# A fused four-layer transformer kernel: steps moved and added in the common order of its engines

## The chip, the cores and the metric

The kernel runs as one program on one core of a Trainium2 chip. What counts is the device time of that core in microseconds, from several runs of each kernel on the same chip. The core has five engines with a queue of instructions each: TensorE (PE: matrix products, and PEld: loads of their weights), VectorE (DVE), ScalarE (ACT), GpSimd (POOL), and SyncE (SP), which here only issues DMAs. They wait for each other on semaphores.

## What is computed

Four transformer blocks on x of shape (4, 512, 128) in float32, conditioned on a vector (4, 128) and on 77 context tokens; 16 heads of width 8. The layers 0, 2 and 3 have full self-attention over 512 tokens, layer 1 has attention in windows of 64. The cross-attention of layer 1 keeps the 16 largest scores of the 77. Layer 0, in short:

```python
c_proj = jax.nn.silu(c) @ W_mod + b_mod
shift_a, scale_a, gate_a, shift_m, scale_m, gate_m = jnp.split(c_proj, 6, axis=-1)
x_norm = modulate(_ln(x), shift_a, scale_a)
q, k, v = jnp.split(x_norm @ W_qkv + b_qkv, 3, axis=-1)
...
x = x + gate_a[:, None] * (attn_out @ W_proj + b_proj)
q_c = _ln(x) @ W_qc + b_qc
k_c, v_c = jnp.split(_ln(context) @ W_kvc + b_kvc, 2, axis=-1)
...
x = x + c_attn_out @ W_cproj + b_cproj
h = jax.nn.gelu(modulate(_ln(x), shift_m, scale_m) @ W_mlp1 + b_mlp1)
x = x + gate_m[:, None] * (h @ W_mlp2 + b_mlp2)
```

## The kernel before

The 16 pairs of layer and batch (`SEQ`) go through five streams, each a generator on each engine:

- H (head, layers 0, 2, 3): the norm ahead of self-attention, queries and keys, split into bfloat16 parts and sent through DRAM into stacks, and the values.
- Y (ahead): for the full layers the scores whose maxima are needed (y0 to y31, L728, with VectorE's maxima at L1588 and L1591) and the transposed maxima (mT, L736); for layer 1 its norm, queries, keys and values.
- A (attention): for the full layers 32 score steps st (L820, with mask L825 in layer 3), ScalarE's exponentials (L1084) and the products of P and V (pv, L837); for layer 1 window maxima (wm, L752), window scores and products.
- R (rest): the gate's products (L966) from condB, keys and values of the context (kv, L971 to L975) from ctxb, the output projection of self-attention (transposes ot at L851, tokens `on` at L1672, transposes at L658, product L863, addition to x at L1689), the norm ahead of the cross-attention (statistics L1637 and L1640, GpSimd's root L1312 and L1314, normalised x L1645, transposes L665 by `turn_z`, affine L1475), q (L981), then for the full layers eight steps cm (scores for the maxima, L883, with VectorE's maxima at L1613), cT, and five steps with cs (scores, L924, exponentials L1152) and co (products, L913, copied to oec by ScalarE at L1043); for layer 1 the top-k attention.
- M (end): the output projection of the cross-attention (its first transposes ot0 at L851 read oec), the last norm, the hidden layer (m1, L998), its activation, and the last product m2 (L1011) with VectorE's addition to x (`residual`).

A body of `bodies()` runs M on pair n-1, R on n, A on n+1, Y on n+2 and H on n+3; it is called body n here, with n from 0. Each stream yields once for each of its steps, on each engine alike. `places` gives each stream's steps positions between 0 and 1 in the body, `order_of` sorts them (ties in the order M, R, A, H, Y), and `run` walks every engine's program through this one order. So an engine meets the steps of all streams in the same order, and a wait in one step holds up all later steps of that engine. The lists `r_uses`, `m_uses` and so on must name as many steps as the generators have yields, and `plan` hands out the PSUM banks from them: a ring "S" of three banks, a ring "P" of two pairs of banks, and one bank "O". A bank is given out again in this order, and the taker waits until its last reader is done. SyncE has a loop of its own over the bodies.

```python
def spread(n, lo, hi):
    return [lo + (hi - lo) * k / n for k in range(n)]
```

With this, R has 22 steps in a full layer and 29 in layer 1, evenly from 0 to 1; A and Y have 33 each in a full layer, from 0.05 to 0.86 and from 0 to 0.93.

At the head of each body, VectorE's R step copies the condition to condB (L1758) and the context to ctxb (L1760); TensorE's R step waits for that (`batch_set`) and does gate and kv at once. In `norm_T`, TensorE has one empty step before `turn_z`. In the last steps of R, ScalarE does the exponentials of cs and after them the copy of co.

Of the kernel before, what the change touches and what calls it, by code (L numbers as in the profile page):

```python
# [15 lines left out]
P = 128  # L16
B, N, C = 4, 512, 128
H, HD = 16, 8
LC = 77
HG = 4  # L20
# [110 lines left out]
def scores_at(i):  # L131

    return [j for j in ((0, 1) if i == 0 else (i + 1,)) if j < G * TT]
# [8 lines left out]
def r_uses(l, b):  # L142

    yield [("S", ("gate",)), ("S", ("kv",))]
    yield from out_proj_uses()
    yield []
    yield [("S", ("nT",))]
    yield [("S", ("q",))]
    if l == 1:
        for i in range(G * TT + TAIL + 1):  # L150
# [6 lines left out]
    else:  # L157
        yield from ([("P", ("cm", i))] for i in range(2 * TT))
        yield [("S", ("cT", i)) for i in range(2)]
        for r in range(HG + 1):  # L160
            yield (([("S", ("co", r // 2 - 1))] if r in (2, 4) else []) +
                   ([("P", ("cs", r, p)) for p in range(2)] if r < HG else []))


def m_uses(l, b):
# [9 lines left out]
    yield [("S", ("m2",))]  # L175

# [31 lines left out]
def places(which, lb, others):  # L208
# [6 lines left out]
    if which == "M":  # L215
        if lb[0] != 1:
            return spread(n, 0.0, 0.42)
        base = spread(n - 4, 0.0, 0.42)
        first = n - 4 - 5
        return sorted(base + [at + 0.012 for at in base[first:first + 4]])  # L220
# [53 lines left out]
def build(nc, a, out):  # L274
    ctx = ExitStack()
    with ctx:
# [332 lines left out]
        def _(pe):  # L609
# [258 lines left out]
            def norm_T(which, l, b, ready, src):  # L868
                yield
                turn_z((which, l, b, "nT"), l, b, ready, 0, src)  # L870
# [3 lines left out]
            def rest(l, b):  # L874
                def cross_attention():
# [29 lines left out]
                    for r in range(HG + 1):  # L905
                        if r in (2, 4):
                            key = ("R", l, b, "co", r // 2 - 1)
# [21 lines left out]
                def topk_attention():  # L929
                    for i in range(G * TT + TAIL + 1):  # L930
# [37 lines left out]
                mm.then_inc(*filled(*key))  # L968
                key = ("R", l, b, "kv")
# [17 lines left out]
            def end(l, b):  # L987
                yield from out_proj("M", l, b, 1, oec, ("R", l, b, "to" if l == 1 else "co", 1), wcproj[:, :],
                                    by_steps if l == 1 else by_heads, mon, moT)
                yield  # L990
# [23 lines left out]
                yield  # L1014

# [5 lines left out]
        def _(act):  # L1021
# [75 lines left out]
            def rest(l, b):  # L1097
                for _ in range(1 + 4 + 3):
                    yield
                if l == 1:  # L1100
                    for i in range(G * TT + TAIL + 1):
# [29 lines left out]
                else:  # L1131
# [11 lines left out]
                    for r in range(HG + 1):  # L1143
                        if r < HG:
                            if r == 2:
                                act.wait_ge(*is_full("R", l, b, "co", 0))
# [7 lines left out]
                        if r == 2 and before(l, b):  # L1154
                            act.wait_ge(*is_full("M", *before(l, b), "ot", TT // 2 - 1))
                        if r in (2, 4):
                            k = r // 2 - 1
                            copy(oec[:, k * N:(k + 1) * N], ("R", l, b, "co", k))
                        yield

            def end(l, b):
# [17 lines left out]
                yield  # L1179

# [4 lines left out]
        def _(pool):  # L1185
# [72 lines left out]
            def rest(l, b):  # L1258
# [35 lines left out]
                add_bias(l, b, 0, xbias)  # L1294
                pool.wait_ge(*is_read("R", l, b, "kv"))
# [670 lines left out]
```

## Time and profile before

| | before |
|---|---|
| median of 3 runs | 1863.61 us (1862.02 to 1863.94) |
| profiled execution, its own time | 1863.14 us |
| its span, first to last instruction | 1861.1 us |
| mean granted clock of TensorE, as a share | 0.862 |
| TensorE busy | 1496.5 us, 80% |
| VectorE busy | 1206.5 us, 65% |
| ScalarE busy | 780.6 us, 42% |
| GpSimd busy | 317.5 us, 17% |

The chain of work that ended last spends 51% of the span on TensorE, 28% on VectorE and 13% on ScalarE. Busy time is the sum of the instructions' durations; TensorE's are modelled at their ends. A wait is the idle time of an engine right before an instruction, put down to the instruction that released it. The granted clock is 1.0 at 2.4 GHz and 0.5 at 1.2 GHz. The starts of the bodies can be read off the copy at L1760: 157.8, 253.1, 351.9, 441.6 (layer 0), 533.2, 638.2, 746.3, 886.2 (layer 1), 1023.2, 1129.5, 1237.2, 1344.9 (layer 2), 1459.7, 1575.6, 1684.3 and 1775.6 us (layer 3).

### The profile page before, as it was taken

To read this page: it belongs to the slowest core of one execution; us is meant where nothing else is said; L and a number is where in the kernel's file an instruction comes from. 1 tells how busy PE (TensorE), PEld (TensorE's weight loads), DVE (VectorE), ACT (ScalarE), POOL (GpSimd) and SP (SyncE) were. 2 spreads that over 40 slices of the span, in tenths; PEclk is the share of its full clock that TensorE was granted. 3 is DMA by queue.
4 is the path that set the end of the run, shared out by engine and by line. 5 is a ranking of instruction groups with operands and counts; after the bars stand their busy time and mean duration, and the time that the engine had idled before them with its cause. 6 is when DMAs were issued, how large, how long until landed. Compare 5 with 4: busy or idle time off the path is not lost.

```text
span 1861.1 us, 25833 instructions
## 1 busy us (share of the span) xinstructions
PE 1496.5 (80%) x9244; PEld 638.0 (34%) x9278; DVE 1206.5 (65%) x4079; ACT 780.6 (42%) x940; POOL 317.5 (17%) x397
## 2 busy tenths in 40 slices
PE   4877988887877777777778887888889898998976
PEld 3112232333434444343333323333332332323243
DVE  5978766534247788889798777667567665664141
ACT  0053545463224334143454553545444344455513
POOL 2001111112121323212212111021212102101020
PEclk8588889898888788687896997989999898999987
DMA  6102010000000001001002010020100102000000
GB/s 215 51 3 54 18 37 1 3 1 1 10 1 28 1 1 42 11 1 52 3 1 53 33 33 21 1 54 1 54 1 17 38 1 54 1 1 9 6 6 6
DMA packets 23367, 42.93 MB, mean 23 GB/s; under 512 B 5883, under 2 KB 16187, under 8 KB 22856
## 3 DMA queue, kind: packets, MB, share of 16 engines
q1 hardware_dynamic: 22664, 36.17, 7.1%
q10 hardware_dynamic: 576, 5.11, 0.7%
q8 instruction: 75, 1.23, 0.3%
q14 instruction: 52, 0.43, 0.1%
HBM read 30.18 MB, written 11.08 MB: 22 GB/s over the span
## 4 chain that ended last, share of the span: by engine, by line
PE 51%; DVE 28%; ACT 13%; issue 5%; POOL 1%; DMA 1%; SPq 1%; DVEq 0%; ACTq 0%; POOLq 0%
DVE mx L1591 7%; PE ps L837 7%; ACT ptc L1152 5%; PE ps L820 4%; PE ps L1011 4%; PE ps L728 4%; PE ps L998 3%; PE ps L825 3%; PE ps L913 3%; PE ps L924 2%; ACT pt L1084 2%; DVE ps L1588 2%; PE ps L851 2%; PE ps L665 2%; PE ps L678 2%
## 5 line engine op out<-in xcount | busy, mean ns | idle before, releaser
L1084 ACT ACTIVATE pt<-ps 128x1024 f32<-128x1024 f32 x384 | 386.7, 1023 | 433.7 <-PE ps L820 263.4
L1591 DVE TENSOR_REDUCE mx<-ps 128x1 f32<-128x512 f32 x512 | 322.1, 681 | 84.0 <-PE ps L728 82.4
L728 PE MATMUL ps<-kstack,qstack 48*128 48x512 bf16 x768 | 230.2, 442 | 48.3 <-DVE mx L1591 25.1
L1588 DVE CUSTOM_DVE_ANT_0 ps<-ps,smask 128x512 f32<-128x512 f32 x256 | 171.5, 713 | 76.9 <-PE ps L728 76.5
L837 PE MATMUL ps<-pt,vs 128*18 128x512 f32 x1536 | 216.2, 637 | 0.4 <-ACT pt L1084 0.4
L820 PE MATMUL ps<-qstack,kstack 51*128 51x512 bf16 x768 | 170.2, 412 | 43.2 <-ACT pt L1084 14.2
L728 PEld LDWEIGHTS ps<-kstack,qstack 48*128 48x128 bf16 x768 | 52.3, 95 | 266.1 <-issue 127.8
L1613 DVE TENSOR_REDUCE cmx<-ps 128x8 f32<-128x616 f32 x96 | 75.9, 795 | 76.5 <-PE ps L889 38.1
L1661 DVE RECIPROCAL mrden<-ps 128x32 f32<-128x32 f32 x32 | 11.3, 354 | 144.0 <-PE ps L851 144.0
L1689 DVE TENSOR_TENSOR x<-ps,x 128x512 f32<-128x512 f32 x48 | 33.1, 690 | 108.2 <-PE ps L1011 82.4
L924 PE MATMUL ps<-e,kwide 64*77 64x512 f32 x384 | 93.4, 604 | 3.8 <-ACT ptc L1152 2.4
L998 PE MATMUL ps<-gact,w 128*128 128x512 f32 x160 | 89.2, 687 | 7.2 <-ACT pt L1084 2.8
L820 PEld LDWEIGHTS ps<-qstack,kstack 51*128 51x128 bf16 x768 | 38.3, 96 | 160.5 <-issue 60.2
L1326 POOL TENSOR_TENSOR e<-late,top 128x308 f32<-128x308 f32 x64 | 45.1, 705 | 272.5 <-DVE top L1718 272.5
L1152 ACT ACTIVATE ptc<-ps,kbias 77x1024 f32<-77x1024 f32 x64 | 67.6, 1105 | 50.4 <-PE ps L924 50.4
L883 PE MATMUL ps<-kwide,qT 32*128 32x308 f32 x384 | 73.6, 471 | 8.3 <-ACT gact L1175 6.3
L1175 ACT ACTIVATE gact<-ps,cols 128x512 f32<-128x512 f32 x48 | 30.4, 684 | 110.9 <-PE ps L998 110.8
L825 PE MATMUL ps<-smask,identb 128*128 128x512 bf16 x222 | 71.5, 391 | 6.2 <-issue 6.2
L1011 PE MATMUL ps<-wm,gact 128*128 128x128 f32 x512 | 67.7, 296 | 5.4 <-issue 5.3
L1043 ACT ACTIVATE late<-ps 128x308 f32<-128x308 f32 x64 | 27.4, 428 | 106.0 <-PE ps L934 87.9
L943 PE MATMUL ps<-ident,e 128*77 128x128 f32 x256 | 48.2, 320 | 29.2 <-DVE e L1741 28.8
L1011 PEld LDWEIGHTS ps<-wm,gact 128*128 128x128 f32 x512 | 65.0, 210 | 18.6 <-issue 10.9
(244 smaller groups left out, 2426.0 us busy)
## 6 DMA issues: line engine op xcount, KB each, us to landing
qk_parts<-split SPq DMA_DIRECT2D x72, 128.0 KB, 2.4
qstack<-qk_parts SPq DMA_DIRECT2D x48, 96.0 KB
kstack<-qk_parts SPq DMA_DIRECT2D x48, 96.0 KB
qstack<-qk_parts SPq DMA_DIRECT2D x48, 64.0 KB
kstack<-qk_parts SPq DMA_DIRECT2D x48, 64.0 KB
w<-in_w ACTq DMA_DIRECT2D x1, 1856.0 KB, 10.1
w<-in_w ACTq DMA_DIRECT2D x1, 1728.0 KB, 14.0
qstack<-qk_parts SPq DMA_DIRECT2D x48, 32.0 KB
```

Source lines behind the costliest of these rows:

```text
L728: pe.matmul(take(*key)[:, :], qstack[r:r + STACK_Q, j * N + t * P:j * N + (t + 1) * P], kstack[r:r + STACK_Q, j * N:(j + 1) * N], start=Tr ...
L820: mm = pe.matmul(pair[:, u * N:(u + 1) * N], kstack[r:r + STACK, col_ + kt * P:col_ + (kt + 1) * P], qstack[r:r + STACK, col_:col_ + N], s ...
L825: mm = pe.matmul(pair[:, u * N:(u + 1) * N], identb[:, :], smask[:, (TT + kt) * N:(TT + kt + 1) * N], start=False, stop=True)
L837: mm = pe.matmul(ob[o_r:o_r + VS, :], head_values(vs, (u * 2 + half) * HG + g, kt), pt[:, o_p:o_p + N], start=j % (2 * TT) == 0, stop=j % ...
L924: mm = pe.matmul(pair[0:LC, u * N:(u + 1) * N], kmax[p][half, r * LC:(r + 1) * LC], qmax[p][half, :], start=True, stop=True)
L998: mm = pe.matmul(pair[:, u * N:(u + 1) * N], wcol(l, "m1", chunk), moT, start=True, stop=True)
L1011: mm = pe.matmul(bank[:, t * C:(t + 1) * C], gact[:, c * N + t * P:c * N + (t + 1) * P], wm2[:, c * C:(c + 1) * C], start=c == 0, stop=c == 3)
L1084: act.activation(pt[:, o_p:o_p + 2 * N], bank_of(*key)[:, :], ACT.Exp, scale=SCALE)\
L1152: act.activation(ptc[0:LC, o_p:o_p + 2 * N], bank_of(*key)[0:LC, :], ACT.Exp, scale=SCALE, bias=by).then_inc(*emptied(*key))
L1588: dve.tensor_tensor_reduce(bank[:, :], bank[:, :], smask[:, t * N:(t + 1) * N], 1.0, TAKEN, ALU.add, ALU.max, m1).then_inc(*emptied(*key))
L1591: dve.tensor_reduce(m1, bank[:, :], AX_X, ALU.max).then_inc(*emptied(*key))
L1613: return dve.tensor_reduce(dst.rearrange("q (u h) -> q u h", u=2), s4.rearrange("q u (h k) -> q u h k", h=HG), AX_X, ALU.max)
```

## The change

In R, gate and kv become two steps, and the norm has two empty steps of TensorE before its transposes where it had one: VectorE normalises in the second of them, and its wait for the transposes comes a step later. In M, the same number stays, as one `yield` is moved into `norm_T`. In the full layers, an empty step goes ahead of each step with a co, and ScalarE copies co before the exponentials of the step rather than after. The top-k attention gets a first step that only does the first scores. In layer 1, M's last addition gets a step of its own after m2. R has 26 steps in a full layer (22 before) and 32 in layer 1 (29 before). M's positions begin at 0.02 or 0.03, behind R's gate step at 0. The copies to condB and ctxb for the next pair are made in the q step of R (`set_batch`), only for the first pair at the head. The diff, with one line around each change:

```diff
@@ -130,7 +130,7 @@
-    return [j for j in ((0, 1) if i == 0 else (i + 1,)) if j < G * TT]
+    return [i + 1] if i + 1 < G * TT else []
@@ -141,13 +141,15 @@
-    yield [("S", ("gate",)), ("S", ("kv",))]
+    yield [("S", ("gate",))]
+    yield [("S", ("kv",))]
     yield from out_proj_uses()
+    yield []
     yield []
...
     if l == 1:
-        for i in range(G * TT + TAIL + 1):
+        for i in range(-1, G * TT + TAIL + 1):
             fills = [("S", ("ts", j)) for j in scores_at(i)]
@@ -158,6 +160,8 @@
         for r in range(HG + 1):
+            if r in (2, 4):
+                yield []
             yield (([("S", ("co", r // 2 - 1))] if r in (2, 4) else []) +
@@ -173,6 +177,8 @@
     yield [("S", ("m2",))]
+    if l == 1:
+        yield []
@@ -214,10 +220,9 @@
         if lb[0] != 1:
-            return spread(n, 0.0, 0.42)
-        base = spread(n - 4, 0.0, 0.42)
-        first = n - 4 - 5
-        return sorted(base + [at + 0.012 for at in base[first:first + 4]])
+            return spread(n, 0.02, 0.43)
+        base = spread(n - 5, 0.03, 0.44)
+        return sorted(base + [at + 0.012 for at in base[-5:]])
     if which == "Y":
@@ -867,6 +872,7 @@
                 yield
+                yield
                 turn_z((which, l, b, "nT"), l, b, ready, 0, src)
@@ -904,6 +910,7 @@
                         if r in (2, 4):
+                            yield
                             key = ("R", l, b, "co", r // 2 - 1)
@@ -927,7 +934,7 @@
                 def topk_attention():
-                    for i in range(G * TT + TAIL + 1):
+                    for i in range(-1, G * TT + TAIL + 1):
                         for j in scores_at(i):
@@ -966,6 +973,7 @@
                 mm.then_inc(*filled(*key))
+                yield
                 key = ("R", l, b, "kv")
@@ -987,7 +995,6 @@
                                     by_steps if l == 1 else by_heads, mon, moT)
-                yield
                 yield from norm_T("M", l, b, mz_ready, mon)
@@ -1012,6 +1019,8 @@
                 yield
+                if l == 1:
+                    yield
@@ -1095,10 +1104,10 @@
             def rest(l, b):
-                for _ in range(1 + 4 + 3):
+                for _ in range(2 + 4 + 4):
                     yield
                 if l == 1:
-                    for i in range(G * TT + TAIL + 1):
+                    for i in range(-1, G * TT + TAIL + 1):
                         for j in scores_at(i):
@@ -1141,9 +1150,14 @@
                     for r in range(HG + 1):
+                        if r in (2, 4):
+                            yield
+                        if r == 2 and before(l, b):
+                            act.wait_ge(*is_full("M", *before(l, b), "ot", TT // 2 - 1))
+                        if r in (2, 4):
+                            k = r // 2 - 1
+                            copy(oec[:, k * N:(k + 1) * N], ("R", l, b, "co", k))
                         if r < HG:
-                            if r == 2:
-                                act.wait_ge(*is_full("R", l, b, "co", 0))
                             for p in range(2):
@@ -1151,11 +1165,6 @@
                                                scale=SCALE, bias=by).then_inc(*emptied(*key))
-                        if r == 2 and before(l, b):
-                            act.wait_ge(*is_full("M", *before(l, b), "ot", TT // 2 - 1))
-                        if r in (2, 4):
-                            k = r // 2 - 1
-                            copy(oec[:, k * N:(k + 1) * N], ("R", l, b, "co", k))
                         yield
@@ -1177,6 +1186,8 @@
                 yield
+                if l == 1:
+                    yield
@@ -1292,6 +1303,7 @@
                 add_bias(l, b, 0, xbias)
+                yield
                 pool.wait_ge(*is_read("R", l, b, "kv"))
@@ -1315,7 +1327,9 @@
                 yield
+                yield
                 if l == 1:
+                    yield
                     for i in range(G * TT + TAIL + 1):
@@ -1331,7 +1345,7 @@
                 else:
-                    for i in range(2 * TT + 1 + HG + 1):
+                    for i in range(2 * TT + 1 + HG + 3):
                         if i == 2 * TT:
@@ -1349,7 +1363,7 @@
                 yield
-                for _ in range((8 if l == 1 else 2) + 1):
+                for _ in range(10 if l == 1 else 3):
                     yield
@@ -1644,8 +1658,7 @@
                                       rstd_[:, t:t + 1], ALU.subtract, ALU.mult).then_inc(z_.sem, 1)
-                if which == "M":
-                    yield
+                yield
                 key = (which, l, b, "nT")
@@ -1690,6 +1703,13 @@
+            def set_batch(l, b):
+
+                src = condT if l == 3 else scondT
+                dve.tensor_copy(condB[:, :], src[:, b:b + 1].broadcast_to([P, P]))
+                src = zctxT if l == 0 else ctxT
+                dve.tensor_copy(ctxb[:, :], src[:, b * LC:(b + 1) * LC]).then_inc(batch_set.sem, 1)
+
             def rest(l, b):
@@ -1705,6 +1725,7 @@
                     marked = None
+                    yield
                     for i in range(G * TT + TAIL + 1):
@@ -1754,10 +1775,8 @@
                     dve.wait_ge(smask_set, 1)
-                src = condT if l == 3 else scondT
-                dve.tensor_copy(condB[:, :], src[:, b:b + 1].broadcast_to([P, P]))
-                src = zctxT if l == 0 else ctxT
-                dve.tensor_copy(ctxb[:, :], src[:, b * LC:(b + 1) * LC]).then_inc(batch_set.sem, 1)
+                if (l, b) == SEQ[0]:
+                    set_batch(l, b)
@@ -1772,6 +1791,7 @@
                 ins.then_inc(*emptied(*key))
+                yield
@@ -1812,6 +1832,8 @@
                 dve.wait_ge(*is_full(*key))
+                if before(l, b, -1):
+                    set_batch(*before(l, b, -1))
                 if l == 3:
@@ -1828,7 +1850,7 @@
                         yield
-                    for _ in range(1 + HG + 1):
+                    for _ in range(1 + HG + 3):
                         yield
@@ -1851,6 +1873,8 @@
                                                  in1=gc, op0=ALU.add, op1=ALU.mult).then_inc(*emptied(*key))
+                    yield
+                if l == 1:
                     yield
```

## Rows read from the trace of the kernel before

**Rows 1.** The page, part 1: busy us, share of the span, instructions.

```profile
PE 1496.5 (80%) x9244; PEld 638.0 (34%) x9278; DVE 1206.5 (65%) x4079; ACT 780.6 (42%) x940; POOL 317.5 (17%) x397
```


**Rows 2.** Sums by stretch, bodies 6 and 10: window, its us, busy by engine, clock, DMA.

```profile
746.00:886.00 140.00, 106.26 (x720) 58.09 (x720) 123.02 (x553) 40.80 (x72) 27.06 (x34) 0.76 0.07 20
...
1237.00:1345.00 108.00, 90.32 (x536) 35.56 (x536) 74.56 (x219) 51.56 (x54) 19.20 (x24) 0.91 0.08 24
```


**Rows 3.** Waits of TensorE, whole span: us in total, times, longest us.

```profile
PE ps L665 <- DVE on L1645: 39.6, 14, 6.1
...
PE ps L966 <- DVE ctxb L1760: 20.6, 15, 3.5
PE ps L913 <- ACT ptc L1152: 20.1, 16, 1.5
...
PE ps L851 <- ACT oec L1043: 11.4, 16, 0.7
PE ps L820 <- DVE cmx L1613: 10.2, 14, 0.9
PE ps L684 <- ACT oec L1043: 9.9, 6, 1.7
...
PE ps L728 <- DVE vc L1799: 7.2, 4, 2.4
...
PE ps L728 <- DVE vc L1808: 6.2, 4, 2.1
```


**Rows 4.** Timeline, end of body 10: start us, us, instruction, [idle before, releaser].

```profile
1335.49 1.16 PE L684 MATMUL ps<-w,yhT 128*128 128x128 f32 x8 [1.68 <-ACT oec L1043]
...
1340.40 1.91 PE L913 MATMUL ps<-ptc,vc 77*18 77x512 f32 x16 [1.45 <-ACT ptc L1152]
...
1342.37 0.60 ACT L1043 ACTIVATE oec<-ps 128x512 f32<-128x512 f32 x1 [2.11 <-PE ps L913]
...
1343.03 0.91 PE L851 MATMUL ps<-by_heads,oec 128*128 128x128 f32 x4 [0.71 <-ACT oec L1043]
1343.97 0.36 DVE L1661 RECIPROCAL mrden<-ps 128x32 f32<-128x32 f32 x1 [4.14 <-PE ps L851]
...
1344.90 0.20 DVE L1760 COPY ctxb<-ctxT 128x77 f32<-128x77 f32 x1
...
1345.15 1.65 PE L966 MATMUL ps<-w,condB 128*128 128x128 f32 x6 [1.22 <-DVE ctxb L1760]
...
1346.84 0.56 DVE L1773 TENSOR_TENSOR gate<-ps,rows 128x384 f32<-128x384 f32 x1 [1.74 <-PE ps L966]
...
1348.12 0.60 PE L728 MATMUL ps<-kstack,qstack 48*128 48x512 bf16 x2
1348.23 0.30 DVE L1782 TENSOR_SCALAR kcT<-ps,cols 128x77 f32<-128x77 f32 x1 [0.83 <-PE ps L975]
...
1350.17 0.68 DVE L1588 CUSTOM_DVE_ANT_0 ps<-ps,smask 128x512 f32<-128x512 f32 x1
1350.31 1.27 PE L728 MATMUL ps<-kstack,qstack 48*128 48x512 bf16 x2 [1.59 <-DVE vc L1799]
```


**Rows 5.** Timeline around the first norm, bodies 5 and 10.

```profile
658.04 2.05 DVE L1645 TENSOR_SCALAR on<-x,mv,rstd 128x128 f32<-128x128 f32 x4 [0.48 <-POOL rstd L1314]
...
1265.98 1.01 PE L665 MATMUL ps<-ident,on 128*128 128x128 f32 x4 [1.85 <-DVE on L1645]
...
1267.24 1.98 PE L998 MATMUL ps<-gact,w 128*128 128x512 f32 x4
```


**Rows 6.** Waits of TensorE in the stretches of body 5, then body 6.

```profile
PE ps L665 <- DVE on L1645: 6.1, 1, 6.1
...
PE ps L665 <- DVE on L1645: 4.0, 1, 4.0
```


**Rows 7.** Sums by stretch, start of body 11: columns as in rows 2.

```profile
1343.00:1357.00 14.00, 10.74 (x41) 5.59 (x43) 9.12 (x31) 1.02 (x1) 3.98 (x6) 0.51 0.01 2
1357.00:1371.00 14.00, 13.29 (x86) 4.99 (x85) 11.23 (x36) 6.72 (x7) 1.27 (x2) 1.00 0.00 1
```


## The prediction, made before the change was run

> **What bounds the kernel now.** I read the page first. TensorE is busy 80% of the span, VectorE 65%, ScalarE 42%, GpSimd 17% [rows 1]. All engines walk through one common order of steps, each in order, so what counts is where TensorE stands still at the head of its queue. The sums by stretch [rows 2] cut the span at the starts of bodies (body n is the one in which stream R works on the n-th pair of layer and batch, counted from 0; body 10 runs from 1237 to 1345 us). A full body such as 10 keeps TensorE busy for 90.32 of 108 us and VectorE for 74.56, so TensorE sets it and some 17 us are gaps. In body 6, of layer 1, VectorE is busy 123.02 of 140 us: there VectorE sets the pace and a filled gap of TensorE buys little.
>
> The waits of TensorE over the whole span [rows 3] price the gaps. Six kinds stand at places where the diff adds or moves a step: transposes of the first norm (L665) for the normalised x in `on`, 39.6 us in 14 waits; the gate products (L966) for ctxb, 20.6 in 15; the cross products (L913) for ptc, 20.1 in 16; M's first transposes (L851) for oec, 11.4 in 16; the scores behind kv (L728) for vc, 7.2 + 6.2 in 8; the values (L684) for oec, 9.9 in 6. Together 115.0 us. The timeline across a body's end [rows 4] shows them in a row: values 1.68, cross products 1.45, oec 0.71, ctxb 1.22, vc 1.59, that is 6.65 us within 17.
>
> **The change, part by part.** *First norm.* In R, VectorE's z and TensorE's transposes of it were one step; now TensorE has an empty step there. By the positions in `places`, a full body has between the two a score step of A with a product of P and V, one or two more steps of Y and A, and M's first hidden product. That last one alone (L998) is 1.98 us of work, against a wait of 1.85 [rows 5]; so all of the wait goes. In layer 1, body 5 has one such wait of 6.1 us and body 6 one of 4.0 [rows 6]: mean 5.05, times 4 bodies is 20, which leaves 20 for the ten others. Of those I keep 17 (the last body has little to fill with). In layer 1 TensorE waits because VectorE works through two statistics and two normalisations at a stretch; only VectorE's own idle time can be won, 0.48 us right before its z, which itself takes 2.05 [rows 5]. Window work of TensorE now lies between M's normalisation and R's, so I take a third, 6.5. Term: 23.5; bounds 17 and 39.6.
>
> *Condition set ahead.* The copies to condB and ctxb (0.20 each [rows 4]) leave the head of the body for the q step of the body before. The 1.22 at L966 goes in all 15; where VectorE paces, some returns: 18, bounds 10 and 20.6. The copies now stand between "q is full" and qT, so the release of q comes 0.4 us later and the first cm waits on that: between 0 (a step of Y and one of A lie between) and 0.4 x 15 = 6. I take 6.
>
> *Cross products.* With the empty steps cs3 moves ahead of the values and of mT, and both stand between cs3 and the second co; the values alone are 1.16 us of work against 1.45 of wait [rows 4]. Bodies 2, 3, 14 and 15 have fewer such steps: 15 of 20.1. ScalarE now copies oec before the two exponentials of its step instead of after, so the S bank that the values take is free when they come: 9 of 9.9. The copy of 0.60 us [rows 4] in front delays exponentials if it has to wait for co; but the product of cs2 follows co and takes longer than the copy, so that costs nothing; if ScalarE paced there, it would be 0.60 x 16 = 10.
>
> *Gate, then M, then keys.* Gate (1.65) and the scores y0 (0.60) now stand between the last co and M's first transposes, which wait for a copy of 0.60 [rows 4]: 11 of 11.4. kv comes after y1, and its bank is asked for again not by the next score but by M's second transposes. To follow this queue: VectorE has gate 0.56, y0 (two maxima of 0.68 as at 1350.17, some 0.8 each with what follows it), M's first tokens (0.9, from 1343.97 to 1344.90 with the first copy), y1, then kv, 1348.23 to 1350.17 or 1.9 us [rows 4]. Begun 1.9 us after TensorE's gate, it is through with kv at about 8.5. TensorE, held by the banks of y0 and of M's first transposes, comes to M's second ones at about 8.3. So the wait for vc nearly goes, but where the queue is fuller it stays: 7 of 13.4, and a new wait there of 0.4 x 15 = 6 is set against it. GpSimd's keys come a step later, and q later still; its wait for kv holds up only M's roots and additions behind it. SP's loops are untouched.
>
> *Last addition, top-k start.* The extra step of layer 1 puts VectorE's wait for m2 behind another step; it frees VectorE, and TensorE does not wait on it: 0. Score 0 of the top-k gets its own step, and R's top-k starts at 10/32 of the body instead of 8/29, 0.037 x 108 = 4 us later. In four bodies that costs between 0 and 16; I take 0, since VectorE has other work until then. The four activations of M's gate fall closer together; ScalarE is busy 40.80 of 140 us [rows 2], so that is worth nothing.
>
> **The sum.** 23.5 + 18 + 15 + 9 + 11 + 7 = 83.5, less 6 and 6, is 71.5 us. The profiled execution took 1863.14 us, 2.0 over its span and 0.5 under the median, so 1863.1 - 71.5 = 1791.6, that is **1792 us**.
>
> **The rivals.**
> *The clock comes back too.* At the start of body 11 the granted clock is 0.51, the lower level (1.2 GHz), for 14 us, and 1.00 in the next 14 [rows 7]. It fell right after the row of waits that the change fills. In that stretch VectorE is busy 9.12 of 14 us, so at most 4.9 less the 2.8 already counted (1.22 + 1.59), 2.1 us, can be won: 12 full bodies make 25, giving 1767. [...]
>
> *VectorE takes over at the head of the body.* The queue worked out above ends within 0.2 us of TensorE's. If it binds, the terms 18, 11 and 7 are lost: 71.5 - 36 = 35.5, giving 1828. For it: after the gate VectorE idles just once, 0.83 us [rows 4], before it has caught up. Against: before that it idled 4.14 and 1.74 [rows 4].
>
> *Slower: the P ring.* cm, cs, A's scores and M's hidden products share two pairs of banks. R has 26 steps where there were 22, so a score of A may meet a cm pair whose maximum is not read yet; now that is 10.2 us in 14 waits, the longest 0.9 [rows 3], one or two a body. Were all 8 cm steps of 12 bodies to wait 0.9, it would be 86 us against 71.5 won: 1878. It decides from 71.5 / 12 = 6.0 us of new waits a full body. Against it: the order still has a Y and an A step between most cm steps.
>
> *It does not bite.* If another chain (R's own, of norm, q, cm, cs, co) sets each body, the waits merely move along it: 1863, within a few us.
>
> **How the numbers follow.** Forecast 0.58, clock 0.14, VectorE 0.14, P ring 0.09, no effect 0.05; the forecast is the likeliest. The range takes in the first three: the clock case with 15 us more of the bounds above gives 1752, and the VectorE case with its 6, 10 and 6 us of possible costs gives 1850. About 0.2%, or 4 us, is what a measurement can tell from no change. Faster 0.58 + 0.14 + 0.14 = 0.86, same 0.05, slower 0.09.
>
> **What the profile would show.** L665 waits for `on` under 20 us in all, in layer 1 alone; L966 none for ctxb; L913 for ptc under 6; L684 for oec none; L851 for oec near 0, with some for vc instead; VectorE's 4.14 before M's first reciprocal shorter. Full bodies of about 102 us in place of 108; a higher clock at their starts if the first rival holds. What would make it wrong: full bodies as long as now with the waits of L820 and L883 for cmx grown; layer-1 bodies longer because the top-k starts later; or long waits of VectorE turned into new waits of TensorE at the head of the body.

## The result, and the profile after

| | before | after |
|---|---|---|
| median, us | 1862.8 (1861.5 to 1863.9, 4 runs) | 1808.8 (1807.8 to 1810.3, 4 runs) |
| ratio, 95% interval | | 0.9709 (0.9694 to 0.9723) |
| span of the profiled execution, us | 1861.1 | 1805.7 |
| mean granted clock | 0.862 | 0.868 |

The change makes the kernel 54 us faster; the forecast was 71.5, and the time lies in the range. The page of after, part 1, against [rows 1]:

```profile
PE 1497.1 (83%) x9278; PEld 621.2 (34%) x9278; DVE 1204.4 (67%) x4079; ACT 770.5 (43%) x930; POOL 317.3 (18%) x397
```

TensorE is busy as long as before, 1497.1 against 1496.5 us (34 matmul records of before are missing, so a few us more), while the span is 55.4 us shorter. So the whole gain is standing time of TensorE. Where it went, by the length of the bodies from one gate step to the next (body 15 to the end of the span), in us:

| R's layer (bodies) | before | after | difference |
|---|---|---|---|
| 0 (0 to 3) | 375.4 | 352.4 | -23.0 |
| 1 (4 to 7) | 490.0 | 492.0 | +2.0 |
| 2 (8 to 11) | 436.6 | 425.3 | -11.3 |
| 3 (12 to 15) | 401.1 | 377.2 | -23.9 |

Full bodies became shorter, by up to 10 us in layer 3; only body 8 grew, from 106.4 to 109.0. Layer 1 gained nothing: bodies 4 and 7 lost 6.5 and 4.0 us, but body 5 grew from 108.1 to 112.3 and body 6 from 139.9 to 148.2. The sums by stretch of after, bodies 6, 10 and 12 and the start of 12 (columns as in [rows 2]):

```profile
722.00:870.00 148.00, 112.50 (x724) 60.28 (x720) 122.19 (x551) 37.16 (x69) 27.12 (x34) 0.72 0.08 19
...
1216.00:1321.00 105.00, 94.06 (x544) 34.30 (x536) 75.14 (x218) 51.65 (x54) 19.19 (x24) 0.87 0.09 24
...
1428.00:1534.00 106.00, 101.24 (x608) 35.52 (x600) 74.46 (x218) 52.23 (x54) 20.21 (x24) 0.97 0.09 26
...
1428.00:1442.00 14.00, 12.29 (x60) 5.22 (x52) 11.33 (x37) 3.67 (x4) 4.14 (x6) 0.76 0.10 23
```

And the same two stretches of body 12 in the trace of before:

```profile
1460.00:1576.00 116.00, 103.24 (x592) 37.27 (x601) 74.54 (x216) 52.00 (x54) 20.25 (x24) 0.93 0.09 22
...
1459.00:1473.00 14.00, 11.06 (x48) 5.87 (x50) 10.31 (x35) 2.05 (x2) 4.15 (x6) 0.63 0.00 1
```

In body 12 TensorE stood 12.8 of 116 us and now stands 4.8 of 106, and its granted clock at the start rose from 0.63 to 0.76. The first 14 us of each of the bodies 9 to 13 show the same: 0.50, 0.62, 0.57, 0.63 and 0.62 before, and 0.64, 0.71, 0.76, 0.76 and 0.76 now. Over the whole of body 10 the clock went the other way all the same, 0.91 [rows 2] to 0.87.

The waits of TensorE in after, whole span (columns as in [rows 3]; L670 is the old L665, L825 the old L820, L856 the old L851, L920 the old L913):

```profile
PE ps L950 <- DVE e L1762: 35.0, 22, 3.0
PE ps L670 <- DVE yz L1512: 30.9, 14, 4.6
PE ps L733 <- DVE mx L1605: 27.8, 51, 1.9
PE ps L825 <- DMA qstack<-m_parts: 19.8, 10, 4.0
...
PE ps L670 <- DVE gact L1659: 11.1, 7, 4.0
PE ps L825 <- DVE cmx L1627: 9.1, 14, 0.9
PE ps L920 <- ACT ptc L1166: 8.0, 8, 1.3
...
PE ps L889 <- DVE cmx L1627: 6.9, 10, 0.9
...
PE ps L670 <- DVE on L1659: 6.4, 3, 3.8
...
PE ps L856 <- DVE gate L1792: 4.3, 5, 2.7
...
PE ps L856 <- DVE vc L1819: 3.3, 2, 2.2
```

And the ones of them in before that [rows 3] does not have:

```profile
PE ps L943 <- DVE e L1741: 28.8, 21, 2.7
...
PE ps L665 <- DVE yz L1498: 22.3, 14, 5.3
...
PE ps L665 <- DVE gact L1645: 7.0, 3, 4.0
...
PE ps L820 <- DMA qstack<-m_parts: 5.7, 2, 3.5
...
PE ps L883 <- DVE cmx L1613: 1.3, 3, 0.9
```

Nearly every wait that was aimed at is gone: `on` 39.6 to 6.4, ctxb 20.6 to none, ptc at the cross products 20.1 to 8.0, oec and vc to a few us. Had each been worth its length, it would be some 95 us. Others grew: in layer 1 the top-k's (L943) for e by 6.2, Y's norm (yz) by 8.6, the norm's transposes behind gact by 4.1, the cm scores by 5.6, and the first scores of A for a DMA, the transposed maxima, by 14.1. The timeline of TensorE at the start of body 12 shows this last one:

```profile
1426.14 0.60 PE L741 MATMUL ps<-ident,mx 128*16 128x128 f32 x4
1426.67 1.91 PE L920 MATMUL ps<-ptc,vc 77*18 77x512 f32 x16
...
1428.51 0.94 PE L973 MATMUL ps<-w,condB 128*128 128x128 f32 x6
...
1429.38 0.39 PE L733 MATMUL ps<-kstack,qstack 48*128 48x512 bf16 x2
...
1430.18 0.63 PE L856 MATMUL ps<-by_heads,oec 128*128 128x128 f32 x4 [0.42 <-DVE gate L1792]
...
1432.14 0.45 PE L979 MATMUL ps<-ctxb,w 128*128 128x77 f32 x2 [0.35 <-DVE gact L1685]
...
1433.87 0.61 PE L825 MATMUL ps<-qstack,kstack 51*128 51x512 bf16 x2 [0.65 <-DMA qstack<-m_parts]
```

At this place the trace of before has waits of 1.45, 0.71, 1.22 and 1.35 us, much as in [rows 4] one body earlier; the longest now are 0.42, 0.35 and 0.65. The six gate products take 0.94 us where they took 1.65.

### The profile page after: what moved, and what is told of

Read it like the earlier page. It is cut to its first block, busy times and chain, and to the rows that moved or that the text cites. A ratio compares the mean times of both kernels' runs of the same rounds, so it can differ in the third digit from the quotient of the medians.

```text
span 1805.7 us, 25844 instructions
## 1 busy us (share of the span) xinstructions
PE 1497.1 (83%) x9278; PEld 621.2 (34%) x9278; DVE 1204.4 (67%) x4079; ACT 770.5 (43%) x930; POOL 317.3 (18%) x397
## 4 chain that ended last, share of the span: by engine, by line
PE 52%; DVE 29%; ACT 7%; issue 6%; DMA 3%; SPq 2%; POOL 1%; DVEq 0%; ACTq 0%; POOLq 0%
PE ps L842 8%; DVE mx L1605 7%; PE ps L1005 4%; PE ps L825 4%; PE ps L1018 4%; PE ps L931 3%; PE ps L733 3%; PE ps L830 3%; PE ps L889 3%; DVE ps L1602 3%; ACT ptc L1166 3%; PE ps L683 2%; DVE cmx L1627 2%; PE ps L856 2%; PE ps L868 2%
## 5 line engine op out<-in xcount | busy, mean ns | idle before, releaser
L825 PE MATMUL ps<-qstack,kstack 51*128 51x512 bf16 x768 | 170.2, 417 | 43.7 <-DMA qstack<-m_parts 19.8
L825 PEld LDWEIGHTS ps<-qstack,kstack 51*128 51x128 bf16 x768 | 38.4, 96 | 146.8 <-issue 51.6
L889 PE MATMUL ps<-kwide,qT 32*128 32x308 f32 x384 | 78.3, 496 | 8.7 <-DVE cmx L1627 6.9
L830 PE MATMUL ps<-smask,identb 128*128 128x512 bf16 x256 | 80.8, 399 | 0.0
L1266 POOL TENSOR_TENSOR x<-x,bias 128x512 f32<-128x512 f32 x48 | 61.5, 1281 | 28.7 <-DVE gact L1659 27.5
L1018 PEld LDWEIGHTS ps<-wm,gact 128*128 128x128 f32 x512 | 61.3, 200 | 12.7 <-issue 12.6
## 6 DMA issues: line engine op xcount, KB each, us to landing
w<-in_w ACTq DMA_DIRECT2D x1, 1856.0 KB, 10.2
```

The source lines that it names most:

```text
L825: mm = pe.matmul(pair[:, u * N:(u + 1) * N], kstack[r:r + STACK, col_ + kt * P:col_ + (kt + 1) * P], qstack[r:r + STACK, col_:col_ + N], s ...
L830: mm = pe.matmul(pair[:, u * N:(u + 1) * N], identb[:, :], smask[:, (TT + kt) * N:(TT + kt + 1) * N], start=False, stop=True)
L889: mm = pe.matmul(pair[:, u * N:u * N + HG * LC], qT[group(g), t * P:(t + 1) * P], kblk[group(g), :], start=True, stop=not masked)
L1018: mm = pe.matmul(bank[:, t * C:(t + 1) * C], gact[:, c * N + t * P:c * N + (t + 1) * P], wm2[:, c * C:(c + 1) * C], start=c == 0, stop=c == 3)
```

## The experiments

All times are ratios to the kernel before, run on the same chip, with the 95% interval; 0.001 is 1.9 us. First five parts of the change were undone one at a time; then some were undone together, and some done alone on the kernel before. The step of M's last addition was never undone by itself, and the top-k's first step only together with the norm's.

**1. The condition set at the head again.**

```diff
-                if (l, b) == SEQ[0]:
-                    set_batch(l, b)
+                set_batch(l, b)
...
-                if before(l, b, -1):
-                    set_batch(*before(l, b, -1))
```

> The changed kernel with the copies to condB and ctxb back at the head of every body; all else as changed. My theory (a wait of TensorE at the head is paid in full wherever TensorE sets the body): the 1.2 us at the gate products come back in 15 bodies, less the 0.4 us that q's release no longer loses, so 1808.8 + 12 to 18, about 1823. Rival (VectorE's queue at the head binds anyway): within 4 us of 1809.

Measured 0.9700 (0.9685 to 0.9714), the same as after. Setting the condition ahead is worth nothing here. The waits of TensorE in this kernel:

```profile
PE ps L825 <- DMA qstack<-m_parts: 12.4, 5, 4.3
...
PE ps L973 <- DVE ctxb L1711: 10.1, 8, 3.5
```

A wait for ctxb of 10.1 us is back, and 7.4 us of the wait for the maxima are gone: TensorE now waits for the one in the shadow of the other.

**2. R's first norm with one empty step again** (in R, all layers; the diff for TensorE, the same on the other engines and in `r_uses`):

```diff
-                yield
+                if which == "M":
+                    yield
                 turn_z((which, l, b, "nT"), l, b, ready, 0, src)
```

> The changed kernel with R's first norm back to one empty step (25 and 31 steps in R); M's norm and all else as changed. My theory: the waits of TensorE for on come back, 1.3 to 1.8 us in each full body and some more around, but in layer 1, where the empty step only pushed R later, bodies 5 and 6 get shorter again. About +15 in the full layers and -5 in layer 1: 1819. Rival (the norm's step is worth its whole 33 us of lost waits everywhere): 1840. Other rival (all of the loss in layer 1 is this step's): bodies 5 and 6 back to 108 and 140 us, 1809 or less.

Measured 0.9775 (0.9758 to 0.9793): 12 us slower than after. The norm's step counts, for half of what I gave it. Bodies 5 and 6 did not get shorter, as I had expected: they take 262.9 us together, and 260.5 in after.

**3. The cross products without their empty steps, ScalarE in its old order.**

```diff
         for r in range(HG + 1):
-            if r in (2, 4):
-                yield []
...
-                        if r in (2, 4):
-                            k = r // 2 - 1
-                            copy(oec[:, k * N:(k + 1) * N], ("R", l, b, "co", k))
                         if r < HG:
+                            if r == 2:
+                                act.wait_ge(*is_full("R", l, b, "co", 0))
```

> The changed kernel without the empty steps ahead of the co steps, and with ScalarE's copy of co behind the exponentials again; all else as changed. My theory: waits of 1.4 us for ptc in 12 bodies and 1.7 for oec at the values in 6 come back, about +24: 1833. If the clock at the body's start hangs on these two waits, layer 3 shows it: its granted clock falls from 0.97 to 0.94 and the time goes to 1840. Rival (the waits merely moved along R's chain): within 4 us of 1809.

Measured 0.9652 (0.9630 to 0.9674): not slower, and faster if anything: by the ratio 11 us, by the medians (1803.2 and 1808.8) 6. Its waits of TensorE:

```profile
PE ps L917 <- ACT ptc L1158: 20.0, 16, 1.5
...
PE ps L823 <- DMA qstack<-m_parts: 7.0, 2, 3.6
```

The whole wait for ptc is back, 20.0 us as in [rows 3]; but the wait for the maxima falls from 19.8 to 7.0. The empty steps had moved the maxima's transposes (mT) behind the scores of cs3: in before they start 8.7 us ahead of the gate step of body 11 (at 1336.48), in after 2.4 us ahead of that of body 12 (at 1426.14). With them moved the maxima's trip through DRAM. SyncE's two issues around the head of body 11 in before, whose gate step is at 1345.15 [rows 4]:

```profile
1339.86 0.31 SPq L566 DMA_DIRECT2D m_parts<-split  x1
...
1341.75 0.57 SPq L570 DMA_DIRECT2D qstack<-m_parts  x2
```

and of body 12 in after, gate step at 1428.51:

```profile
1429.52 0.31 SPq L571 DMA_DIRECT2D m_parts<-split  x1
1431.24 0.57 SPq L575 DMA_DIRECT2D qstack<-m_parts  x2
```

The maxima left 5.3 us ahead of the body's start; now they leave 1.0 us behind it. The same holds for all bodies from 9 to 13 (5.0 to 7.8 us ahead, now 1.0 to 1.2 behind). In experiment 3 they leave 2.3 to 2.7 us ahead, so the cross products' steps make up about half of the shift; the rest comes with the other parts.

The clock at the start did fall, as the expectation had it: over the first 14 us of bodies 11 and 12 from 0.76 and 0.76 to 0.53 and 0.64, and over the whole of body 12 from 0.97 to 0.95. The kernel is not slower for it.

**4. Gate and keys in one step again.**

```diff
-    yield [("S", ("gate",))]
-    yield [("S", ("kv",))]
+    yield [("S", ("gate",)), ("S", ("kv",))]
```

> The changed kernel with gate and kv in one step again, at position 0; M still begins at 0.02. My theory: kv at the head fills the wait for oec as well as the scores do, and the wait for vc comes back at the scores behind it (13 us in all before): +6 to +10, 1817. Rival (the split is what frees the head): +20 and more.

Measured 0.9739 (0.9723 to 0.9755): 6 us slower than after. The wait for vc moves to M's transposes, 15.1 us in two groups, where after has 3.3:

```profile
PE ps L855 <- DVE vc L1824: 9.3, 5, 2.3
...
PE ps L855 <- DVE vc L1815: 5.8, 3, 2.2
```

**5. M at its old positions.**

```diff
-            return spread(n, 0.02, 0.43)
-        base = spread(n - 5, 0.03, 0.44)
+            return spread(n, 0.0, 0.42)
+        base = spread(n - 5, 0.0, 0.42)
```

> The changed kernel with M's positions as before, from 0.0 (M's transposes again ahead of R's gate); all steps as changed. Undoing the four other parts one by one gave back 1.5, 15, -6 and 8 us, far less than the 54 of the whole. My theory: the order gate, y0, M at the head is worth 0.7 us of the wait for oec and some of the copy's cover, 15 bodies, and the clock at the head: +12, 1821. Rival (the parts cover each other at the head, so this one too is nearly free to undo): within 4 us of 1809. Other rival (this part carries the missing 35 us): 1840 or more.

Measured 0.9749 (0.9734 to 0.9764): 7.5 us slower than after. M stands ahead of the gate again, and its 0.7 us for oec is back in all 16 bodies. VectorE again waits long for M's transposes before its first reciprocal, 121.5 us over the span (144.0 in before, 24.9 in after), yet no wait for ctxb comes with it, as here the copies were made in the body before. The one wait of TensorE:

```profile
PE ps L856 <- ACT oec L1052: 11.4, 16, 0.7
```

**6. A later, to hide the maxima's trip.**

```diff
-        return [-0.01] + spread(n - 1, 0.05, 0.86) if lb[0] == 1 else spread(n, 0.05, 0.86)
+        return [-0.01] + spread(n - 1, 0.05, 0.86) if lb[0] == 1 else spread(n, 0.075, 0.875)
```

> The changed kernel with the positions of A in the full layers from 0.075 to 0.875 instead of 0.05 to 0.86; all else as changed. The changed kernel has a new wait that the kernel before hardly had: A's first scores (L825) for the DMA of the transposed maxima, 19.9 us in 10 waits against 5.7 in 2. My theory: the change brought A's first step nearer to mT of the body before, and the round trip through DRAM now sets the head; with A 2.5 us later most of the 16 us outside the prologue go: 1809 - 8 to 15, about 1798. Rival (another wait takes their place, or A's later end meets the co steps): within 4 us of 1809, or slower.

Measured 0.9859 (0.9834 to 0.9883): 28 us slower than after. The cure does not work. Its waits of TensorE, of which after has 30.9 for yz, 19.8 for the maxima and a single one of 1.2 us for the keys' stack:

```profile
PE ps L670 <- DVE yz L1512: 41.1, 15, 4.6
...
PE ps L825 <- DMA qstack<-m_parts: 11.5, 6, 3.7
PE ps L733 <- DMA kstack<-qk_parts: 10.6, 8, 2.0
```

The maxima's wait falls by 8 us, and Y's scores wait as much longer for their stacks, which SyncE loads only when the attention that used them two pairs back is done. More waits grew: those for yz by 10.2, those for vc at M's transposes by 7.1. In all, the profiled execution is 24.1 us longer than that of after: TensorE stands 13.7 us longer and is busy 10.4 us longer (1507.5 us), at a mean granted clock of 0.857 where after has 0.868. Why the clock is lower is not settled.

**7. Layer 1 as before: one empty step in its norm, its top-k starting with two scores.** The rest as in after; the positions follow from the number of steps.

```diff
-    return [i + 1] if i + 1 < G * TT else []
+    return [j for j in ((0, 1) if i == 0 else (i + 1,)) if j < G * TT]
...
-    yield []
+    if l != 1:
+        yield []
     yield [("S", ("nT",))]
     if l == 1:
-        for i in range(-1, G * TT + TAIL + 1):
+        for i in range(G * TT + TAIL + 1):
```

> The changed kernel with layer 1 alone back to one empty step in R's first norm and to a top-k that begins with the first two scores in one step (30 steps instead of 32 in R). Bodies 5 and 6 are 4.2 and 8.3 us longer in the changed kernel. My theory: they are longer because the top-k begins 5 to 9 us later into a body whose end it sets; with both steps gone they go back to some 108 and 141 us, and bodies 4 and 7 stay: 1809 - 10 = 1799. Rival (the two bodies are longer because of M's later and denser steps and the lower clock of 0.80 and 0.72): within 4 us of 1809.

Measured 0.9631 (0.9608 to 0.9653), median 1795.4 us: 14.5 us faster than after; of the versions with the reference's result only experiment 9 is as fast. Its sums by stretch, bodies 5 and 6:

```profile
607.00:716.00 109.00, 80.76 (x674) 52.19 (x671) 87.63 (x500) 41.43 (x74) 32.49 (x37) 0.85 0.06 17
716.00:860.00 144.00, 105.71 (x721) 57.14 (x721) 121.77 (x551) 42.36 (x74) 27.06 (x34) 0.75 0.08 21
```

Body 5 is at 108.4 us again (112.3 in after), body 6 at 144.0 (148.2); that is 8.1 of the 12.7 us by which its profiled execution is shorter. And this though the waits for `on` are back:

```profile
PE ps L826 <- DMA qstack<-m_parts: 22.4, 11, 3.8
PE ps L671 <- DVE on L1661: 20.6, 6, 5.2
```

**8. The norm's empty step alone, on the kernel before.**

```diff
                 yield
+                yield
                 turn_z((which, l, b, "nT"), l, b, ready, 0, src)
```

> The kernel before with the empty step of R's first norm alone (23 and 30 steps in R); nothing else of the change. The undo runs gave 15 us for this part. My theory (its waits are TensorE's own and it works by itself): 1865 - 15 to 20, about 1847. Rival (it only pays together with the split at the head, since each alone leaves the next wait): over 1858.

Measured 0.9919 (0.9892 to 0.9945): 15 us. The waits of TensorE in the same run:

```profile
PE ps L729 <- DVE mx L1593: 34.8, 56, 1.9
...
PE ps L729 <- DVE mx L1590: 9.4, 18, 1.5
...
PE ps L666 <- DVE on L1647: 2.4, 1, 2.4
```

The wait for `on` falls by 37.2 us, and of that 17.0 us come back one place later, where Y's scores wait for their maxima (44.2 in both groups; before had 25.1 and 2.1). VectorE has the same work, only in another order, so part of the wait just moved.

**9. Experiment 7 with the cross products undone too** (the edits of 3 and 7 together).

> The changed kernel with both undoings that came out faster: layer 1 with one empty step in the first norm and the top-k's old start, and the full layers without the empty steps ahead of the co steps and with the old order of ScalarE. Theory (they act in different bodies and add): 0.9631 and 0.9652 against 0.9709 give 0.957 of the kernel before, about 1785. Rival (the undoing of the cross products won nothing, its lower median was the spread of its four runs, 1797 to 1810): as the layer-1 version alone, 0.963, 1796.

Measured 0.9629 (0.9600 to 0.9658): the same as experiment 7. The two gains do not add up.

**10. Condition and cross products both undone** (the edits of 1 and 3 together).

> The changed kernel with two parts undone together that were free to undo one at a time: the copies to condB and ctxb back at the head, and the cross products as before. Theory of cover: each refills a wait of 10 to 12 us that A's wait for the DMA of the maxima would otherwise take at the head (it fell from 19.9 to 12.4 and to 7.0 us), so together they overdraw it: +12 to +16 over the changed kernel, ratio 0.977 to 0.980. Rival (both are worth nothing in themselves): the two single results add, 0.964.

Measured 0.9673 (0.9659 to 0.9687): not slower than after. So they do not cover for each other; in this order neither is worth anything. In this kernel TensorE does not wait for ctxb at all, although the copies stand at the head.

**11. The maxima's DMAs left out.** A contracts the 48 rows that are left, and the exponentials take another scale, so the result is not the reference's.

```diff
-                if "Y" in body and body["Y"][0] in FULL:
-                    m_rows(*body["Y"])
...
-                pe.wait_ge(mstack_in.sem, mstack_in.value(l, b, 3))
+                pe.wait_ge(m_split.sem, m_split.value(l, b, 1))
```

> The changed kernel without the DMAs of the transposed maxima: they are neither written to DRAM nor read back, A's scores contract 48 rows instead of 51, TensorE waits for VectorE's split instead of the DMA, and the exponentials take a scale of 1e-6, so the softmax is not the reference's. All steps stay where they are. This prices the wait for that DMA alone: theory, it sets the head of the body, so the 16.3 us outside the prologue go and nothing takes their place: ratio 0.962 to 0.966, about 1796. Rival (the wait only covers VectorE's queue at the head, and TensorE stops at M's second transposes or the scores instead): within 0.002 of 0.971.

Measured 0.9615 (0.9595 to 0.9636): 17.5 us faster than after, of the 19.8 that the wait took. This wait is worth nearly its length: little else was hidden behind it.

**12. The norm's step, the split of gate and keys, and M's positions, on the kernel before.** Nothing else of the change.

```diff
-    yield [("S", ("gate",)), ("S", ("kv",))]
+    yield [("S", ("gate",))]
+    yield [("S", ("kv",))]
     yield from out_proj_uses()
+    yield []
     yield []
...
-            return spread(n, 0.0, 0.42)
-        base = spread(n - 4, 0.0, 0.42)
+            return spread(n, 0.02, 0.43)
+        base = spread(n - 4, 0.03, 0.44)
```

> The kernel before with three parts alone: the empty step in R's first norm, gate and kv in two steps, and M's positions from 0.02 and 0.03. Neither the condition set ahead, nor the cross products' steps, nor the top-k's own first step, nor M's last addition. With ahead and cross undone together TensorE waits for ctxb nowhere and for oec in 0.7 us, so the order gate, y0, M seems to remove these waits by itself: in the kernel before, VectorE's copies stood behind M's tokens, which waited for co. Theory: these three parts carry the whole, ratio 0.967 as with the two undone, 1802; against 0.992 for the norm's step alone that leaves 45 us to split and place. Rival (the top-k's own step or M's last addition carries a part too): 0.975 or more. Other rival (the top-k's later start costs, and is gone here): 0.963.

Measured 0.9664 (0.9648 to 0.9679): 63 us, so three parts of the change carry all of it and more. With experiment 8 this prices split and positions together: 0.9919 - 0.9664 is 0.0255, or 47 us, of which undoing either alone loses 6 to 7.5. Waits of TensorE:

```profile
PE ps L916 <- ACT ptc L1155: 20.1, 16, 1.5
...
PE ps L822 <- DMA qstack<-m_parts: 8.2, 3, 3.5
```

And its timeline at the start of body 12:

```profile
1421.83 2.24 PE L916 MATMUL ps<-ptc,vc 77*18 77x512 f32 x16 [1.45 <-ACT ptc L1155]
1424.00 1.65 PE L969 MATMUL ps<-w,condB 128*128 128x128 f32 x6
...
1426.39 1.08 PE L853 MATMUL ps<-by_heads,oec 128*128 128x128 f32 x4 [0.20 <-DVE gate L1781]
```

The gate products follow the cross products without a wait, though nothing was set ahead.

## Why the prediction was right and wrong

The direction and its cause held: the gain is TensorE's standing time, won by other work between a producer and its reader. Which parts of the change win it did not. Step by step:

*First norm, 23.5 us.* Right in kind, mis-sized. The wait fell by 33.2 us, but the step is worth 12 us (undone) to 15 (alone). What I left out is that the scores behind it wait for the same VectorE: 17.0 of 37.2 us came back there in experiment 8. For layer 1 I had 6.5 us of gain; with its norm and top-k as before the kernel is 14.5 us faster.

*Condition set ahead, 18 us.* This step failed; beside the other parts it is worth 0 (experiments 1 and 10). Alone on the kernel before it was not run. The row in [rows 4] is right: 1.22 us for ctxb, in 15 bodies. But the copy was not late for its own sake. It stood on VectorE behind M's first reciprocal, which waited 4.14 us for M's transposes and they for the last co [rows 4]. Once the gate step stands ahead of M in the common order, the copy no longer stands behind that reciprocal, and that was another edit of the same change: in experiments 10 and 12, with the copies at the head, TensorE waits 0 and 0.2 us for ctxb. In experiment 1 it has 8 such waits, 10.1 us, as there the maxima's later transposes put their work on VectorE right ahead of the copy (at the start of body 12 the copy comes at 1431.93, behind 2.5 us of such work); that wait only hides a part of the one for the DMA. So I took the length of the wait for the price of this edit, though another edit of the change removes it as well.

*Cross products 15 and values 9.* This failed too: 0, or a few us lost. Experiments 3, 10 and 12, without these steps, all lie below after with their whole intervals (0.9652, 0.9673 and 0.9664 for 0.9709); experiment 9 against 7 shows no difference. The wait did fall by 12.1 us; the wait for the maxima rose by 14.1. The step that failed by name is "SP's loops are untouched": true of their code, but I followed no transfer from its producer on TensorE (mT) past the moved steps to its reader. I had even written that cs3 moves ahead of mT. The trip takes 4.35 us from issue (1429.52) to use (1433.87) in body 12, and 5.20, 6.07 and 4.48 in bodies 10, 11 and 13; it was hidden by some 5 us of lead and by what TensorE did at the head; now the lead is gone. The Trainium skill (DMA: Bandwidth & Descriptors, Anatomy of one DMA) gives a transfer that GpSimd issues a fixed cost of about 2.0 us, most of it the confirmation that the data have landed. Here SyncE issues both; this trace has the same order of size: write to read 1.72 us, read to use 2.63.

*Gate, then M, then keys: 11 and 7, less 6.* Much too small: together they bring 47 us once the norm's step is there. I priced only the waits with these names. In experiment 12 that order takes away four: oec (11.4 to 0.7), vc at Y's scores (13.4, of which 5.1 stand at M's transposes instead), ctxb (20.6 to 0.2) and the values' wait for oec (9.9 to none). That is 49.3 us, near the 47, so the list of waits in this step was too short. The agreement is a loose one: between the profiled executions of experiments 8 and 12 TensorE stands 44.1 us less, but is busy 10.2 us longer, and the span is 33.9 us shorter; the execution profiled in 12 was the slowest of its five. Why undoing them one at a time shows only 6 and 7.5: with M at its old place, the condition set ahead keeps the ctxb wait away; with gate and keys in one step, the values' wait does not return either. What one part no longer did, another still did. (That experiments 4 and 5 lack those waits is in their rows; that this is the whole of the 47 is argued, as neither part was run alone on the kernel before.) That the total was only 17 us off was luck: this error and those before it had opposite signs.

*Top-k start and last addition, 0.* The top-k starts later. Its first scores in body 6 of before, which begins at 746:

```profile
779.46 1.64 PE L934 MATMUL ps<-kwide,qT 128*128 128x308 f32 x4
```

and of after, where it begins at 722:

```profile
764.39 0.79 PE L941 MATMUL ps<-kwide,qT 128*128 128x308 f32 x2
```

They come 33 us behind the start of the body in before and 42 in after; I had foreseen 4 of these 9. Bodies 5 and 6 did become longer, by 12.5 us together, against my 0 of 0 to 16: this term of the sum was mis-sized, and of my signs of being wrong the one on longer bodies in layer 1 came about. Their growth goes with the start of the top-k. Body 6 in several kernels, in us:

| kernel | from gate step to first score | from there to the end | body 6 |
|---|---|---|---|
| before | 33.0 | 106.9 | 139.9 |
| 8, norm's step alone | 37.3 | 107.4 | 144.7 |
| 7, layer 1 as before | 38.1 | 105.9 | 144.0 |
| after | 42.3 | 105.9 | 148.2 |
| 12, three parts | 41.4 | 109.7 | 151.1 |
| 5, M's old positions | 38.3 | 109.4 | 147.7 |
| 2, without the norm's step | 37.4 | 114.1 | 151.5 |
| 4, gate and keys in one step | 36.9 | 117.4 | 154.3 |

In the first four rows the rest of the body is the same within 2 us, so the body grows by as much as the top-k starts later; in body 5 it is much the same (4.8 us later and 4.2 longer in after). In the last two rows the rest is longer too, and why is open. No single one of the norm's step, the split, M's positions and the top-k's own step is needed for the longer bodies: experiments 2, 4, 5 and 12 each lack another of them, and bodies 5 and 6 take 261 to 266 us in all four, where they take 248.0 in before, 252.4 in experiment 7 and 253.5 in experiment 8. The two edits of experiment 7 were not run apart, and no run moved the start alone, so the start is argued from these rows and not shown.

*The rivals.* The clock rival is right for the start of the bodies and not for the sum. Over the first 14 us the granted clock rose in all bodies from 9 to 13, but TensorE's busy time over the span is the same, and in layer 2 the rest of the body gave it back (body 10: 0.91 to 0.87); why, is open. VectorE did not take over at the head of the body; what did in part was a DMA, which I had not named. The P ring cost little: the waits for cmx went from 10.2 and 1.3 to 9.1 and 6.9, that is 4.5 us, far from 6.0 a body.

*What was to be seen.* `on` under 20: yes, 6.4 in three waits, though one of them is in layer 0. ctxb none: yes. ptc under 6: no, 8.0. The values' wait for oec none: yes. oec near 0 and some vc: yes, 0.7 us and 3.3. VectorE's wait before M's first reciprocal shorter: yes, from 144.0 us over the span to 24.9, but its wait for the gate products, now the first at the head, grew from 24.7 to 92.5. Full bodies of about 102 us for 108: 104.5 and 104.3 in bodies 9 and 10, whose clock fell, and 105.5 for 115.9 in body 12.

**Open:** why the clock is lower with A at later positions, and in layer 2 of after; what beside the start of the top-k lengthens layer 1 in experiments 2 and 4; which of layer 1's two edits costs its 14.5 us, of which bodies 5 and 6 show 8.1. A version with experiment 7's layer 1 and an earlier mT was not tried; by experiment 11 it has up to 17 us to win.

## What to carry to other kernels

In a common order over several streams, a wait's length in the list is not its price: ask what is late next behind it, and whether another edit removes it already. Undo each part alone and also do parts alone; here undoing showed 6 and 7.5 us for two edits that are worth 47 together beside a third, and waits of 20 us whose filling was worth nothing. When steps move past each other, follow every transfer from the producer of its data to its reader across the body's border, even if no line of the issuing engine changes.

## What the runs showed of the hardware

A trip of 48 KB through DRAM and back takes 4.35 to 6.07 us from its issue to its use (bodies 10 to 13 of after), and the wait for it was a wait of nearly full price (17.5 of 19.8 us) where nothing covered it.

The clock goes with one short wait, and not with any. At the start of body 11 the six gate products take 1.65 us (the 1.2 GHz level) in all six kernels that keep the wait for ptc of 1.45 us right ahead of the cross products: before and experiments 3, 8, 9, 10 and 12. They take 0.83 to 0.94 us (the 2.4 GHz level) in all eight without it, also in experiment 1, which waits 1.21 us for ctxb there. The steps that fill this wait also move other work of TensorE there, so the wait is not shown to be the cause. The higher clock bought no time by itself: experiments 3, 10 and 12 are the faster ones against after.

Around layer 1 the new order lets ten of ScalarE's 68 table loads go, and its busy time fell from 780.6 to 770.5 us; what that is worth in the kernel's time no run shows. One of them in before, with what follows:

```profile
1270.55 1.28 ACT L1084 ACT_TABLE_LOAD   x1
1271.84 1.94 ACT L1084 ACTIVATE pt<-ps 128x1024 f32<-128x1024 f32 x2
```

The Trainium skill (ScalarE: Activation LUTs, What ACT_TABLE_LOAD costs) gives the load 1.28 us and adds a drain of 1.38 us. The trace agrees on the load and shows no such drain here: the activation ahead ends at 1270.53, and the next one starts 1.29 us after the load did.
